# High halves of the output weights made one unit earlier on ScalarE, and another order of copies, mask and taps on VectorE

## The chip, the core and the metric

The kernel runs on one core of a Trainium2 chip. The metric is the device time of one execution in microseconds (us). The time before is the median of three runs. The engines are called TensorE (PE in the profile, PEld for its weight loads), VectorE (DVE), ScalarE (ACT), GpSimd (POOL) and SyncE (SP, which issues the DMAs).

## What is computed

One layer over 1024 positions of width 512: a state-space mixer, gated by a small feed-forward, with a residual. Cut to what matters (`xn` is the normalised input):

```
proj = xn @ in_proj_w.T
gate, hBC, dt = split(proj)                  # 8192, 8192 + 2*8*128, 128 columns
hBC = silu(conv1d(hBC, conv_w, 4 taps) + conv_b)
x, B, C = split(hBC)                         # 128 heads of 64; 8 groups of 128
dt = softplus(dt + dt_bias);  A_dt = -exp(A_log) * dt
# per chunk of 128 positions and head:
M = (C @ B.T) * exp(segment_sum(A_dt))       # lower triangle
Y = M @ (x * dt) + (C @ state_before) * exp(cumsum(A_dt))
state = decayed state + (B * decay).T @ (x * dt)
y = rmsnorm(Y + D * x) * norm_w * silu(gate)
s = y @ out_proj_w.T
out = x_in + s * silu(ffn(xn))
```

## The kernel before

**Tiles and units.** The 128 heads are worked in 8 groups (g) of two half groups of 8 heads. A group has 16 units: for each half group, its 8 chunks of 128 positions. The first and the last group are written out; the six between are one hardware loop. While the units of a group run, the kernel also makes the tiles of the half group after: x, B and C tiles (projection, 4 convolution taps, silu) and gate tiles (projection, silu). A fixed table, `PLAN`, says which tile is projected in which unit: x and gate tiles alternate in units 0 to 7, B in unit 8, C in unit 9, then the next half group's x and gate tiles, with x2 in unit 13 and x3 in unit 14.

**Precision by halves.** Each fp32 product on TensorE is three matmuls of fp32r halves: high by high, high by low, low by high. So the input weights (`w_hi`, `w_lo`), the gated output (`yg_hi`, `yg_lo`) and the output weights (`wo_hi`, `wo_lo`) each exist twice. The output weights are loaded once in a half group (`wo_raw`, 4 blocks of 512 columns, with `norm_w` as a column that scales them). ScalarE makes the four `wo_hi` (line 812), VectorE then the four `wo_lo` (line 1048: raw times norm minus high). GpSimd makes `w_lo` (line 602) and `yg_lo` (line 649).

**Order of the work.** Nothing is scheduled by a planner. Each engine has its own program, written by hand as a loop over units, and the engines meet by counting semaphores. Within an engine the order is that of the text, so an instruction that waits holds all that stand behind it. In unit u:

- TensorE: two halves of the projection of this unit's tile (24 matmuls on line 1220, into `pa`), the segment matmuls of unit u+1 between them (`p_seg`, line 1255), the chunk (16 matmuls on lines 1271 and 1275, into `p_y`), the chunk's own state (`p_st`, line 1287), the first half of the transposes of the tile made before (4 matmuls, line 1244, into `p_xb`), the out-projection of unit u-1 (12 matmuls on line 1220, into `p_out`), the second half of the transposes into the same bank, and a second tile's projection where there is one.
- VectorE: the taps of a second tile, if any; in units 1 and 9 `split_wo`; then for unit u+1 the decayed C (`eb`, line 1009, which waits for a DMA) and the clamp of `p_seg` (line 999); then for unit u the skip (line 1017), the gate (line 1042), the new state (`st`, line 1029); then the mask of unit u+1 (`m_t`, two instructions, line 989); then the copies of the transposed halves (`x_tm`, line 972; `b_nx`, line 976; for C `g_nx`, line 978), with the three taps of this unit's tile (line 960) between them; then the sum of the out-projection (`acc`, line 1035).
- ScalarE: the high half of the next input weights; the two halves of the tile from `pa`; in units 1 and 9 `split_wo` between them; `tap0`; the Exp table, two exponentials of `p_seg` (line 795), the Silu table; the square (line 805), `yg_hi` (line 800), which waits for the out-projection of unit u-1; the silu of this unit's tile (line 779, waits for VectorE's taps); the skip term (line 787), which SyncE stores.

The second half of the transposes may start only when VectorE's copy of the first half is done, since both use one bank of PSUM (the wait in `transpose_out`). The out-projection waits for the four `wo_lo`:

```
def project_out(U, wo_count):
    ge(pe, s_ylo, U + 1)
    ge(pe, s_wolo, wo_count)
    ge(pe, s_acc, U)
```

Of the kernel before, what the change touches and what calls it, by code (L numbers as in the profile page):

```python
# [26 lines left out]
C = L // P  # L27
# [88 lines left out]
def build(nc, hidden, w_in, w_out, dt_par, w_ffn, w_lr, bm_b, out):  # L116
    ctx = ExitStack()
    with ctx:
# [169 lines left out]
        def ge(eng, s, n):  # L288

            if isinstance(n, At):  # L290
                n = n.value()
            if not isinstance(n, int):
                eng.wait_ge(s, n)
            elif n > 0:
                eng.wait_ge(s, n)
# [11 lines left out]
        def is_last(g):  # L307
            return isinstance(g, int) and g == G - 1
# [10 lines left out]
        def conv_before(g, u):  # L319

            if u == 0 or (is_last(g) and u > C):
                return []
            return [t for t in tiles_of_unit(g, u - 1) if t.conv]
# [415 lines left out]
        def _(act):  # L739
# [57 lines left out]
            def y_hi(U):  # L797
                ge(act, s_yg, U + 1)
                ge(act, s_op, U)
                act.activation(yg_hi[:], yg[:], ACT.Copy).then_inc(s_yhi, 1)  # L800
# [6 lines left out]
            def split_wo(g, hg):  # L807

                ge(act, s_wo, At(g, 32, 16 * hg + 16))
                ge(act, s_op, unit(g, hg * C))  # L810
                for i in range(TH):
                    act.activation(wo_hi[:, i], wo_raw[:, i, 0:DIM], ACT.Copy,
                                   scale=wo_raw[:, i, DIM:DIM + 1]).then_inc(s_wohi, 1)
# [75 lines left out]
            def body(g):  # L889
                for u in range(UNITS):  # L890
                    U = unit(g, u)
                    now = made(g, u)
                    more = not (is_last(g) and u == UNITS - 1)
                    for t in early_split(g, u):
                        split_hi(t)
                    if now:
                        from_psum(now[0], 0)
                    if u % C == 1:
                        split_wo(g, u // C)
                    for t in late(g, u):  # L900
                        silu(t)
                    if now:
                        from_psum(now[0], 1)
                        if now[0].conv:
                            tap0(now[0])
                    if more:
                        act.preload_act_table(ACT.Exp)  # L907
                        seg_exp(g, u + 1)
                    if now:
                        act.preload_act_table(ACT.Silu)  # L910
                    for t in later_split(g, u):
                        split_hi(t)
                    square(g, u)
                    y_hi(U)
                    if now and now[0].conv:
                        silu(now[0])
                    for t in x_before(g, u):
                        skip_term(t, cv)
                    if is_last(g) and u > C:
                        act.preload_act_table(ACT.Silu)  # L920
                        ffn_silu(u - C - 1)
                    if is_last(g) and u in (C, C + 4):
                        split_ffn(u // (C + 4))
                    for t in now[1:]:
                        from_psum(t, 0)
                        from_psum(t, 1)
                        if t.conv:
                            tap0(t)
# [8 lines left out]
        def _(dve):  # L937
# [26 lines left out]
            def take_xb(t, b):  # L964

                ge(dve, s_xb, t.n.times(2) + (b + 1))
                cs = slice(4 * b, 4 * b + 4)
                if t.kind == "x":
                    hb = t.target % 2
                    if b == 0:  # L970
                        ge(dve, s_xdt, unit(t.g, (t.target - 1) * C))
                    ins = dve.tensor_copy(x_tm[:, hb, cs, t.i * P:(t.i + 1) * P], xb_bank(t, b))  # L972
                elif t.kind == "B":
                    if b == 0:
                        ge(dve, s_bc, At(t.g, 5, 5 if t.target else 0))
                    ins = dve.tensor_copy(b_nx[:, cs], xb_bank(t, b))
                else:
                    ins = dve.tensor_tensor(g_nx[:, cs], xb_bank(t, b),
                                            mask[:][:, None, :].to_broadcast([P, 4, P]), ALU.mult)
                ins.then_inc(s_xbv, 1)  # L980
# [38 lines left out]
            def next_state(g, u):  # L1019

                c = u % C
                if c < C - 1:
                    ge(dve, s_stm, leaves_state(g, u) + 1)
                    ge(dve, s_yd, unit(g, u))
                    if c == 0:
                        ins = dve.tensor_copy(st[:, 1], p_st[:])
                    else:
                        ge(dve, s_sdec, decays_state(g, u) + 1)
                        ins = dve.tensor_tensor(st[:, (u + 1) % 2], p_st[:], st_dec[:], ALU.add)
                    ins.then_inc(s_st, 1)  # L1030
# [132 lines left out]
            def body(g):  # L1163
                for u in range(UNITS):
                    U = unit(g, u)
                    now = made(g, u)
                    for t in late(g, u):
                        taps(t)
                    if u % C == 1:
                        split_wo(g, u // C)  # L1170
                    if not (is_last(g) and u == UNITS - 1):
                        decayed_c(g, u + 1)
                        clamp(g, u + 1)
                    add_skip(g, u)
                    gate_of(g, u)
                    next_state(g, u)
                    if u == UNITS - 1 and not is_last(g):
                        take_over(g_cur, g_nx, s_m, unit(g, UNITS).times(2), s_xbv, At(g, 20, 2 * (6 + 6)))
                        dve.wait_ge(s_bc, 5 * g + 6)
                    if not (is_last(g) and u == UNITS - 1):  # L1180
                        masked(g, u + 1)
                    before = conv_before(g, u)
                    for t in before:
                        take_xb(t, 0)
                    if now and now[0].conv:
                        taps(now[0])
                    for t in before:
                        take_xb(t, 1)
                    if not (is_first(g) and u == 0):
                        add_out((u - 1) % C, U - 1)  # L1190
                    if u == UNITS - 1 and not is_last(g):
                        take_halves(b_cur, b_nx, s_stm, leaves_state(g, UNITS), s_xbv, At(g, 20, 2 * (6 + 5)))
                        take_halves(c_cur, c_nx, s_cd, At(g, 2 * C - 2, 2 * C - 2), s_silu, At(g, 10, 6 + 6))
# [273 lines left out]
```

## Time and profile before

| what | value |
| --- | --- |
| median of 3 runs | 2016.69 us (2012.69 to 2017.70) |
| profiled execution, its own time | 2018.17 us |
| span, first to last instruction | 2016.5 us |
| mean granted TensorE clock | 0.954 |
| busy share: TensorE, VectorE, GpSimd, ScalarE | 89%, 70%, 60%, 58% |
| DMA, mean over the span | 131 GB/s |
| chain that ended last, by engine | PE 43%, DVE 20%, issue 10%, ACT 8%, DMA 4% |

The profile is of one execution. In its rows a line is that of the kernel, "out<-in" are the program's names, "xN" counts instructions that were put together, and what stands in brackets behind "<-" is how long the engine sat idle before and which instruction ended that. The granted clock is a share of full speed: 1.00 is 2.4 GHz and 0.50 is 1.2 GHz, and there is nothing between them but means. One group takes about 238 us, so the rows of one group stand for seven or eight places in the run. The rows below are of the fourth group and of the end of the third.

### The profile page before, as it was taken

Reading aid. Unit: us, or ns where it says so; the run is one execution under the profiler, and the core shown is the slowest. Engines: PE = TensorE matmul, PEld = TensorE weight load, DVE = VectorE, ACT = ScalarE, POOL = GpSimd, SP = SyncE. Lnnn points to the kernel's source line nnn. Section 1 sums busy time; section 2 is a strip of 40 time slices with the busy share of each in tenths; the row PEclk is TensorE's granted clock in tenths of the full one; section 3 lists DMA queues with packets and bytes.
Section 4 is the critical chain, followed back from the end, with each engine's and each line's share of the span. In section 5 each row is a group of like instructions: output and inputs, shape, how many; then the busy total and the mean of one; then the engine's idle time right before and its main releaser. Section 6 shows DMA issues by size and latency. Waiting matters only on the chain.

```text
span 2016.5 us, 33077 instructions
## 1 busy us (share of the span) xinstructions
PE 1801.6 (89%) x10246; PEld 1350.9 (67%) x10372; DVE 1403.7 (70%) x1590; ACT 1172.9 (58%) x1528; POOL 1204.1 (60%) x1238
## 2 busy tenths in 40 slices
PE   6778989998988989899898989989898899989896
PEld 5556766676766767667665767667676676767664
DVE  7667776777667785677857767567766778586744
ACT  4456665666646666466655566656564666565542
POOL 5336764676646666466745766457654667557653
PEclk9899999999989999899998999989999999999988
DMA  3334443443434444444443444444443444435331
GB/s 117 97 113 152 146 136 119 150 148 127 145 113 130 134 137 126 123 150 138 133 124 116 154 135 129 125 134 148 139 132 113 146 137 139 131 126 175 123 128 63
DMA packets 214931, 264.78 MB, mean 131 GB/s; under 512 B 17377, under 2 KB 153697, under 8 KB 214724
## 3 DMA queue, kind: packets, MB, share of 16 engines
q1 hardware_dynamic: 214724, 262.28, 40.9%
q8 instruction: 99, 1.62, 0.3%
q14 instruction: 108, 0.88, 0.1%
HBM read 190.01 MB, written 72.22 MB: 130 GB/s over the span
## 4 chain that ended last, share of the span: by engine, by line
PE 43%; DVE 20%; issue 10%; ACT 8%; DMA 4%; SPq 1%; DVEq 1%; ACTq 0%; POOL 0%
PE pa L1220 25%; DVE cv L960 8%; PE p_out L1220 4%; DVE m_t L989 4%; PE p_y L1271 3%; PE p_st L1287 3%; PE p_y L1275 3%; PE p_xb L1244 2%; DMA sgx_d<-cv 2%; ACT L907 2%; DVE x_tm L972 2%; ACT xT L779 1%; DVE eb L1009 1%; ACT sg_out L760 1%; PE p_xb L1220 1%
## 5 line engine op out<-in xcount | busy, mean ns | idle before, releaser
L1220 PE MATMUL pa<-xn_hi,w_hi 128*128 128x512 f32 x1160 | 504.4, 435 | 32.0 <-issue 18.3
L1220 PE MATMUL pa<-xn_lo,w_hi 128*128 128x512 f32 x1160 | 470.7, 406 | 0.0
L1220 PE MATMUL pa<-xn_hi,w_lo 128*128 128x512 f32 x1160 | 469.8, 405 | 0.0
L960 DVE SCALAR_TENSOR_TENSOR cv<-raw,w_par,cv 128x1023 f32<-128x1023 f32 (+2 forms) x240 | 374.2, 1559 | 69.1 <-ACT cv L769 60.6
L649 POOL TENSOR_TENSOR yg_lo<-yg,yg_hi 128x512 fp32r<-128x512 f32 x128 | 186.9, 1460 | 274.6 <-ACT yg_hi L800 274.3
L1009 DVE TENSOR_TENSOR eb<-eb,c_cur 128x1024 f32<-128x1024 f32 x112 | 169.3, 1512 | 252.5 <-DMA eb<-e_d 252.2
L602 POOL TENSOR_TENSOR w_lo<-w_raw,w_hi 128x512 fp32r<-128x512 f32 x144 | 194.7, 1352 | 240.8 <-DVE cv L960 143.5
L1220 PEld LDWEIGHTS pa<-xn_hi,w_hi 128*128 128x128 f32 x1160 | 228.4, 197 | 83.4 <-issue 27.9
L625 POOL TENSOR_TENSOR xdt<-x_tm,tm 128x512 f32<-128x512 f32 x128 | 146.9, 1147 | 227.2 <-PE p_y L1275 117.7
L1220 PE MATMUL p_out<-wo_hi,yg_hi 128*128 128x512 f32 x512 | 237.1, 463 | 48.2 <-DVE wo_lo L1048 42.0
L754 ACT ACTIVATE raw<-pa 128x512 f32<-128x512 f32 x160 | 94.1, 594 | 307.7 <-PE pa L1220 307.7
L1220 PEld LDWEIGHTS pa<-xn_hi,w_lo 128*128 128x128 f32 x1160 | 225.7, 195 | 55.8
L1220 PEld LDWEIGHTS pa<-xn_lo,w_hi 128*128 128x128 f32 x1160 | 226.8, 196 | 48.6 <-issue 0.2
L779 ACT ACTIVATE xT<-cv 128x1024 f32<-128x1024 f32 x72 | 76.3, 1060 | 248.8 <-DVE cv L960 245.3
L1220 PE MATMUL p_out<-wo_lo,yg_hi 128*128 128x512 f32 x512 | 210.1, 410 | 0.0
L1220 PE MATMUL p_out<-wo_hi,yg_lo 128*128 128x512 f32 x512 | 209.4, 409 | 0.0
L1271 PE MATMUL p_y<-m_t,xdt 128*64 128x128 f32 x2048 | 198.1, 280 | 1.6 <-issue 1.6
L989 DVE SCALAR_TENSOR_TENSOR m_t<-p_seg,g_cur 128x512 f32<-128x512 f32 x256 | 163.9, 681 | 22.0 <-ACT p_seg L795 20.7
L1275 PE MATMUL p_y<-eb,st 128*64 128x128 f32 x1792 | 174.8, 274 | 0.0
L1244 PE MATMUL p_xb<-ident,xT 128*128 128x128 f32 x556 | 92.7, 292 | 82.2 <-DVE x_tm L972 61.6
L795 ACT ACTIVATE p_seg<-p_seg 128x512 f32<-128x512 f32 x256 | 137.1, 580 | 47.5 <-DVE p_seg L999 46.3
L907 ACT ACT_TABLE_LOAD x127 | 162.9, 1283 | 2.2
(201 smaller groups left out, 3233.2 us busy)
## 6 DMA issues: line engine op xcount, KB each, us to landing
sgx_in<-sgx_d SPq DMA_DIRECT2D x128, 512.0 KB, 3.7
eb<-e_d SPq DMA_DIRECT2D x112, 512.0 KB, 4.6
w_raw<-w_in SPq DMA_DIRECT2D x145, 260.0 KB, 3.9
sgx_d<-sg_out SPq DMA_DIRECT2D x68, 512.0 KB, 3.8
sgx_d<-cv SPq DMA_DIRECT2D x60, 512.0 KB, 3.7
wo_raw<-w_out SPq DMA_DIRECT2D x16, 1032.0 KB, 8.2
acc<-hidden SPq DMA_DIRECT2D x4, 512.0 KB, 5.5
seg_r<-seg_d SPq DMA_DIRECT2D x128, 6.0 KB
```

The source lines that it names most:

```text
L602: pool.tensor_tensor(w_lo[:, t.slot].rearrange("p k n -> p (k n)"), w_raw[:, t.slot, 0:KD * P], w_hi[:, t.slot].rearrange("p k n -> p (k n ...
L625: pool.tensor_tensor(xdt[:], xv, bc(0), ALU.mult).then_inc(s_xdt, 1)
L649: pool.tensor_tensor(yg_lo[:], yg[:], yg_hi[:].bitcast(F32), ALU.subtract).then_inc(s_ylo, 1)
L795: act.activation(p_seg[:, b], p_seg[:, b], ACT.Exp).then_inc(s_exp, 1)
L907: act.preload_act_table(ACT.Exp)
L960: dve.scalar_tensor_tensor(out=cv[:, j:L], in0=raw[:, 0:L - j], scalar=w_par[:, t.slot, 3 - j:4 - j], in1=cv[:, j:L], op0=ALU.mult, op1=AL ...
L989: dve.scalar_tensor_tensor(out=m_t[:, b * 4:b * 4 + 4], in0=p_seg[:, b].rearrange("p (h l) -> p h l", h=4), scalar=1.0, in1=g_cur[:, u % C ...
L1009: dve.tensor_tensor(eb[:, u % 2], eb[:, u % 2], c_cur[:, c][:, None, :].to_broadcast([P, HH, P]), ALU.mult).then_inc(s_cd, 1)
L1220: ins = pe.matmul(out, a, b, start=first and i == 0, stop=last and i == n - 1)
L1244: ins = pe.transpose(bank[:, i], xT[:, c * P:(c + 1) * P], ident[:])
L1271: ins = pe.matmul(p_y[HD * j:HD * j + HD, t], xdt[:, 2 * t + j], m_t[:, 2 * t + j], start=True, stop=not c)
L1275: ins = pe.matmul(p_y[HD * j:HD * j + HD, t], st[:, u % 2, 2 * t + j], eb[:, u % 2, 2 * t + j], start=False, stop=True)
```

## The change

Two moves in the program text; no instruction is added, taken away or given other data.

1. ScalarE makes the four `wo_hi` in unit 0 (and 8) of a half group, behind `yg_hi` and ahead of the silu, and no longer in unit 1 (and 9) between the two halves of the tile.
2. VectorE copies the first transposed half ahead of the mask, the second half behind the mask, and only then makes the taps. Before, the order was mask, first half, taps, second half. In the last unit of a group the first half comes ahead of the copy of `g_cur` too.

```diff
@@ ScalarE, body of unit u
                     if now:
                         from_psum(now[0], 0)
-                    if u % C == 1:
-                        split_wo(g, u // C)
                     for t in late(g, u):
                         silu(t)
...
                     square(g, u)
                     y_hi(U)
+                    if u % C == 0:
+                        split_wo(g, u // C)
                     if now and now[0].conv:
                         silu(now[0])
@@ VectorE, body of unit u
                     next_state(g, u)
+                    before = conv_before(g, u)
+                    for t in before:
+                        take_xb(t, 0)
                     if u == UNITS - 1 and not is_last(g):
                         take_over(g_cur, g_nx, s_m, unit(g, UNITS).times(2), s_xbv, At(g, 20, 2 * (6 + 6)))
                         dve.wait_ge(s_bc, 5 * g + 6)
                     if not (is_last(g) and u == UNITS - 1):
                         masked(g, u + 1)
-                    before = conv_before(g, u)
                     for t in before:
-                        take_xb(t, 0)
+                        take_xb(t, 1)
                     if now and now[0].conv:
                         taps(now[0])
-                    for t in before:
-                        take_xb(t, 1)
                     if not (is_first(g) and u == 0):
                         add_out((u - 1) % C, U - 1)
```

What this moves on ScalarE, in units 0 and 1 of the first group, before (`yg_hi` is of unit 0, the first `sg_out` the first half of unit 1's gate tile):

```order
L805 ACTIVATE y<-sgx_in 128x512
L800 ACTIVATE yg_hi<-yg 128x512
L779 ACTIVATE xT<-cv 128x1024
L787 ACTIVATE cv<-xT,d_par 128x1024
L744 ACTIVATE w_hi<-w_raw 128x512
L760 ACTIVATE sg_out<-pa 128x512
L812 ACTIVATE wo_hi<-wo_raw 128x512 x4
L760 ACTIVATE sg_out<-pa 128x512
```

and of the change:

```order
L805 ACTIVATE y<-sgx_in 128x512
L800 ACTIVATE yg_hi<-yg 128x512
L812 ACTIVATE wo_hi<-wo_raw 128x512 x4
L779 ACTIVATE xT<-cv 128x1024
L787 ACTIVATE cv<-xT,d_par 128x1024
L744 ACTIVATE w_hi<-w_raw 128x512
L760 ACTIVATE sg_out<-pa 128x512 x2
```

The four `wo_hi` have moved ahead of the silu (`xT`), the skip term and the next weights' high half, and the two halves of the gate tile now follow each other.

On VectorE, unit 9, in which B is transposed and C gets its taps, before:

```order
L1029 TENSOR_TENSOR st<-p_st,st_dec 128x512
L989 SCALAR_TENSOR_TENSOR m_t<-p_seg,g_cur 128x512 x2
L976 COPY b_nx<-p_xb 128x512
L960 SCALAR_TENSOR_TENSOR cv<-raw,w_par,cv 128x1023
L960 SCALAR_TENSOR_TENSOR cv<-raw,w_par,cv 128x1022
L960 SCALAR_TENSOR_TENSOR cv<-raw,w_par,cv 128x1021
L976 COPY b_nx<-p_xb 128x512
L1035 TENSOR_TENSOR acc<-p_out,acc 128x512
```

and of the change:

```order
L1029 TENSOR_TENSOR st<-p_st,st_dec 128x512
L976 COPY b_nx<-p_xb 128x512
L989 SCALAR_TENSOR_TENSOR m_t<-p_seg,g_cur 128x512 x2
L976 COPY b_nx<-p_xb 128x512
L960 SCALAR_TENSOR_TENSOR cv<-raw,w_par,cv 128x1023
L960 SCALAR_TENSOR_TENSOR cv<-raw,w_par,cv 128x1022
L960 SCALAR_TENSOR_TENSOR cv<-raw,w_par,cv 128x1021
L1035 TENSOR_TENSOR acc<-p_out,acc 128x512
```

The first copy has passed the two masks, and the second has passed the three taps. Units 10 and 14 move in the same way, with `g_nx` and `x_tm`. In the units that transpose a tile but have no taps at that place (1, 3, 5, 7, 11, 12, 15) only the first copy and the mask have changed places. On TensorE, GpSimd and SyncE nothing is moved.

## Rows read from the trace of the kernel before

**Rows 1.** The page: span, and busy time of each engine.
```profile
span 2016.5 us, 33077 instructions
...
PE 1801.6 (89%) x10246; PEld 1350.9 (67%) x10372; DVE 1403.7 (70%) x1590; ACT 1172.9 (58%) x1528; POOL 1204.1 (60%) x1238
```

**Rows 2.** Waits: engine, line, releaser: us in total, times, longest.
```profile
DVE eb L1009 <- DMA eb<-e_d: 252.2, 63, 11.2
...
PE p_xb L1244 <- DVE x_tm L972: 61.6, 53, 3.2
...
DVE wo_lo L1048 <- ACT wo_hi L812: 43.2, 15, 4.0
PE p_out L1220 <- DVE wo_lo L1048: 42.0, 13, 5.9
...
PE p_xb L1244 <- DVE b_nx L976: 18.0, 7, 3.2
```

**Rows 3.** Timeline of ScalarE, units 0 and 1: start, us, instruction, [idle before].
```profile
852.21 0.61 ACT L800 ACTIVATE yg_hi<-yg 128x512 fp32r<-128x512 f32 x1
856.05 1.06 ACT L779 ACTIVATE xT<-cv 128x1024 f32<-128x1024 f32 x1 [3.22 <-DVE cv L960]
...
859.19 2.55 ACT L812 ACTIVATE wo_hi<-wo_raw 128x512 fp32r<-128x512 f32 x4
```

**Rows 4.** Timeline of VectorE, unit 1.
```profile
859.93 3.71 DVE L1048 SCALAR_TENSOR_TENSOR wo_lo<-wo_raw,wo_hi 128x512 fp32r<-128x512 f32 x4 [3.40 <-ACT wo_hi L812]
863.57 2.06 DVE L1009 TENSOR_TENSOR eb<-eb,c_cur 128x1024 f32<-128x1024 f32 x1
...
867.47 0.69 DVE L1029 TENSOR_TENSOR st<-p_st,st_dec 128x512 f32<-128x512 f32 x1
868.07 1.28 DVE L989 SCALAR_TENSOR_TENSOR m_t<-p_seg,g_cur 128x512 f32<-128x512 f32 x2
869.27 0.68 DVE L972 COPY x_tm<-p_xb 128x512 f32<-128x512 f32 x1
```

**Rows 5.** Timeline of TensorE, unit 1: first and second transposes, out-projection between them.
```profile
859.81 0.60 PE L1244 MATMUL p_xb<-ident,xT 128*128 128x128 f32 x4
863.70 0.80 PE L1220 MATMUL p_out<-wo_hi,yg_hi 128*128 128x512 f32 x1 [3.29 <-DVE wo_lo L1048]
...
868.56 0.63 PE L1220 MATMUL p_out<-wo_hi,yg_lo 128*128 128x512 f32 x1
870.00 0.66 PE L1244 MATMUL p_xb<-ident,xT 128*128 128x128 f32 x4 [0.82 <-DVE x_tm L972]
```

**Rows 6.** Stretches: us, busy PE, PEld, DVE, ACT, POOL; granted clock, DMA, GB/s.
```profile
818.40:821.80 3.40, 3.37 (x10) 2.89 (x11) 3.36 (x2) 1.00 (x2) 2.32 (x2) 0.50 0.41 98
...
862.80:869.60 6.80, 5.49 (x12) 3.80 (x12) 6.77 (x9) 4.02 (x6) 1.67 (x2) 0.50 0.26 79
...
975.40:978.80 3.40, 3.10 (x10) 2.61 (x11) 3.37 (x3) 0.10 (x1) 3.14 (x3) 0.50 0.72 220
```

**Rows 7.** The instructions of line 1048: ns shortest, median, longest.
```profile
L1048 DVE SCALAR_TENSOR_TENSOR wo_lo<-wo_raw,wo_hi x64: 737/771/1767, 151.8 to 1908.6; 128x512 fp32r<-128x512 f32 x64
```

**Rows 8.** Timeline of VectorE, unit 9.
```profile
964.93 4.41 DVE L1048 SCALAR_TENSOR_TENSOR wo_lo<-wo_raw,wo_hi 128x512 fp32r<-128x512 f32 x4 [2.22 <-ACT wo_hi L812]
...
974.96 0.68 DVE L976 COPY b_nx<-p_xb 128x512 f32<-128x512 f32 x1
```

**Rows 9.** Timeline of TensorE: second transposes of units 14 and 9.
```profile
818.43 1.11 PE L1244 MATMUL p_xb<-ident,xT 128*128 128x128 f32 x4 [2.80 <-DVE x_tm L972]
...
975.71 1.11 PE L1244 MATMUL p_xb<-ident,xT 128*128 128x128 f32 x4 [3.24 <-DVE b_nx L976]
```

**Rows 10.** Timeline of VectorE, unit 14: the mask.
```profile
816.48 1.29 DVE L989 SCALAR_TENSOR_TENSOR m_t<-p_seg,g_cur 128x512 f32<-128x512 f32 x2 [0.33 <-ACT p_seg L795]
```

**Rows 11.** Timelines of VectorE and TensorE, unit 10: taps, second transposes.
```profile
989.83 3.91 DVE L960 SCALAR_TENSOR_TENSOR cv<-raw,w_par,cv 128x1023 f32<-128x1023 f32 x3
...
990.34 0.83 PE L1242 MATMUL p_xb<-c_nx,xT 128*128 128x128 f32 x6
```

## The prediction

> **What bounds the kernel now.** I read the page first, then the list of waits, then one group of sixteen units in the timelines of TensorE, VectorE and ScalarE, and last the granted clock in short stretches. The page says that TensorE is busy for 89% of the span [rows 1]; the other engines have idle time of their own, so what counts is what TensorE waits for. The list of waits names three such things [rows 2]: the second half of the transposes waits for VectorE's copy of the first half (61.6 us over 53 waits for x tiles, 18.0 us over 7 for the B tile), and the out-projection waits for the low half of its weights, wo_lo (42.0 us, 13 times). The last one has a cause behind it: VectorE itself waited 43.2 us for ScalarE's wo_hi. Together they are 122 us, 6% of the span, and each repeats at the same unit of every group.
>
> The timelines show how. In unit 1 ScalarE has nothing to do for 3.22 us before the silu at 856.05, but makes the four wo_hi only at 859.19 [rows 3]. VectorE sits idle for 3.40 us until the first is there, then makes four wo_lo in 3.71 us [rows 4]. TensorE has its first half of transposes done at 860.41, and starts the out-projection at 863.70 after 3.29 us [rows 5]. After that wait the granted clock is 0.50 for 6.8 us, the lower of the two levels, and the twelve matmuls take 5.5 us, from 863.70 to 869.19; at the upper level, twice as fast, they would take some 2.8 us [rows 5, 6]. The same fall stands behind the waits of unit 14 (2.80 us) and unit 9 (3.24 us) [rows 6, 9].
>
> **The change part by part.** The sum is made against the profiled execution: 2018.2 us, with a span of 2016.5 [rows 1]; it lies 1.5 us above the median of the three runs, 2016.7.
>
> *wo_hi on ScalarE, moved.* In unit 0 (and 8) it now stands between yg_hi, which ends at 852.82, and the silu at 856.05. Its four instructions took 2.55 us, the wait there is 3.22 us [rows 3], so I cost it at nothing; the cover is 0.67 us larger than the work. With the cover gone altogether it would be 2.55 us at 16 places, 41 us, and it would then delay a silu. It waits for no new thing: yg_hi, one instruction ahead, already waits for the same out-projection, and the raw weights were loaded half a group earlier. No DMA moves.
>
> *(a) Unit 1, eight groups.* VectorE's 3.40 us of idle time goes, so wo_lo starts at 856.5. The four took 3.71 us here and 4.41 in unit 9 [rows 4, 8]; at the shortest, 0.74 each [rows 7], they take 3.0. I take the row of the place, 3.7: they end at 860.2, before the first transposes, so the out-projection starts at 860.4. VectorE's stretch from the end of wo_lo (863.64) to the end of the state add (868.16) is 4.5 us; then comes the copy of the first half, 0.68 us, now ahead of the mask. It ends at 865.4, and TensorE's second half starts there, not at 870.00: 4.6 us. The out-projection at the upper clock ends at 863.2, so a wait of some 2 us for the copy is left. 8 x 4.6 = 37 us; the ends are 8 x 3.3 = 26 (the wait alone) and 8 x 6.1 = 49 (wo_lo in 3.0, and eb in 1.2 where the row shows 2.06).
>
> *(b) Unit 9, seven groups* (the last group makes no tiles there). VectorE's wait of 2.22 us goes, and the copy b_nx stands ahead of the two masks (1.28 us): it starts 3.4 us earlier than 974.96 [rows 8], and so does TensorE's second half, at 975.71 after 3.24 us of waiting [rows 9]. The half clock behind it, 3.10 us of work in 3.4 us at 0.50 [rows 6], would go too, half of that: 1.6. Together 5.0. Against it stands unit 10, where the taps are now queued behind the copy of the second half: TensorE's second half there starts at 990.34, and the taps started at 989.83 [rows 11]. They must now wait for about 0.8 us of matmuls and a copy of 0.68, that is till 991.9, 2.1 us later. ScalarE's silu, the skip term, its store and GpSimd's weight split are queued behind those taps. I take 3.4 of the 5.0: 7 x 3.4 = 24 us; the ends are 7 x 1.3 = 9 and 7 x 5.0 = 35.
>
> *(c) Unit 14, seven groups.* The state add ends about 0.33 us before the mask's start at 816.48 [rows 10], so the copy can start at 816.1, where it stood behind both masks at 817.7. TensorE's wait falls from 2.80 us to 1.2 [rows 9]: 1.6 us. After a wait of 1.2 us I expect no fall of the clock: those in rows 6 all stand behind waits of 2.80 us and more [rows 5, 9]. 3.37 us of work at 0.50 [rows 6] gives 1.7 back. 7 x 3.3 = 23 us; without the clock 7 x 1.6 = 11. The taps of this unit start one mask-and-copy later, some 0.4 us, and TensorE's transposes of that tile follow a whole projection later, so I cost that at nothing; with no cover it is 7 x 0.4 = 3.
>
> *(d) The other copies.* Of the 61.6 us, 7 x 2.80 belong to unit 14 and 8 x 0.82 to unit 1, which leaves 35 us in small waits, in units 3, 5, 7, 12 and 15. Everywhere the copy comes up to 1.28 us earlier, the time of the two masks [rows 4]. The mask is delayed by one copy, 0.68 us, and who needs it is the chunk of the next unit, behind a whole projection: nothing. But in these units VectorE also waits for eb, 252.2 us over 63 waits [rows 2], and a loop that runs through that DMA does not shorten with TensorE. Between 0 and 35 I take half, 18 us.
>
> Sum: 37 + 24 + 23 + 18 = 102 us, so 2018.2 - 102 = 1916, and 1915 against the median. The ends of the terms give 46 us (1970) and 142 us (1875).
>
> **The rivals.**
> *Drawn-out wo_lo, 1942 us.* The pieces of wo_lo have a median of 0.77 us but a longest of 1.77 [rows 7], and the burst of unit 9, 4.41 us for four, must have held long ones [rows 8]. Moved to an earlier place, all four may meet GpSimd's work: 4 x 1.77 = 7.1 us, 3.4 more than in (a), 8 x 3.4 = 27 us off the gain. Against it: the median. The Trainium skill (SBUF — State Buffer, section "SBUF: two separate sides") states that VectorE and GpSimd share one pair of ports as an exclusive lock, and that an instruction with two SBUF inputs blocks for the whole of the other's; the trace agrees in kind, with 0.74 against 1.77 us.
>
> *Another loop takes over, about 1985 us.* eb is issued only after ScalarE's square of the unit before; VectorE then decays C, adds the skip, makes state, mask and taps, and ScalarE's silu and next square follow. If that loop is nearly as long as TensorE's, (b), (c) and (d) are taken back and only part of (a) stays: 30 us. For it speak the 252.2 us of VectorE on eb [rows 2]; against it that these waits end mostly before TensorE's own part.
>
> *All of it taken back*: the same loop is exactly as long in every unit, 2017 us. Speaks for it only that three engines are busy for 58 to 70% and wait for each other [rows 1].
>
> *Slower, about 2045 us.* In units 9, 10 and 14 the taps are now behind the second half, which TensorE does only after the out-projection. If VectorE waits there and the silu behind the taps becomes what TensorE's next transposes wait for, (b), (c) and (d) are void, since the wait only changes its name, and each of the 21 places loses from 2.1 us (unit 10, above) to 4.3 (with an out-projection's remaining part): 44 to 90 us, against 37 from (a). The middle is about +30. It decides from the point where the taps come later than the projection (twice the out-projection's matmuls, some 5.6 us) and the chunk that stand ahead of those transposes; a delay of 2.1 us does not reach it, which speaks against.
>
> **How the numbers follow.** The forecast has 0.66, the drawn-out wo_lo 0.08, the other loop 0.14, all taken back 0.05, slower 0.07. A measurement of this kernel can tell about 0.3%, 6 us, from no change. Faster is 0.66 + 0.08 + 0.14 = 0.88, the same 0.05, slower 0.07. The range runs from the better end of the terms, 1878, to 1975: it takes in the forecast's ends and the drawn-out wo_lo, and leaves out most of the other loop, no change and slower.
>
> **What would show it.** In the profile after, the row of TensorE waiting for wo_lo should be near 0 and VectorE's wait for wo_hi gone; if the out-projection still waits over 1 us in unit 1, (a) is wrong. The B tile's 18.0 us should fall below 14, the x tiles' 61.6 to about 40 (some 2 us in unit 1 are new). The clock should stay up behind units 1, 9 and 14, and the mean clock rise from 0.954; if it falls there still, (b) and (c) are over by the half. VectorE should show a new wait for the transposes ahead of its taps in unit 10, some 2 us. If ScalarE's silu waits for nothing in unit 0, the wo_hi are not covered. A time above 1975 would mean that waits of the same size turned up on TensorE under other names.

## The result, and the profile after

The changed kernel takes 1948.1 us (median of 4 runs, 1933.8 to 1950.4) against 2016.8 us: a ratio of 0.965, with a 95% interval of 0.961 to 0.970, 69 us less. The forecast was 1915 us in a range of 1878 to 1975. The profile below is of an execution of 1933.78 us, 13 us faster than any other of its kernel; a later profile of the same kernel, of 1951.31 us, shows the same waits (on wo_lo 31.0 us, on x tiles 25.5 us, on eb 312.8 us).

The span and the busy time of each engine, from the page of the kernel after:

```profile
span 1932.1 us, 33203 instructions
...
PE 1771.9 (92%) x10372; PEld 1336.4 (69%) x10372; DVE 1410.5 (73%) x1590; ACT 1170.0 (61%) x1528; POOL 1216.9 (63%) x1238
```

The 126 matmuls that this page has above the one of before [rows 1] are no new work: the trace of before lacks 126 records of the segment matmuls of line 1255 (130 there, 256 here). So TensorE's two busy times are not set against each other.

The mean granted clock rose from 0.954 to 0.969 in this execution and to 0.963 in the later one. The list of waits of the kernel after (us in total, times, longest), to be read beside [rows 2]:

```profile
DVE eb L1009 <- DMA eb<-e_d: 307.6, 67, 11.1
...
PE p_out L1220 <- DVE wo_lo L1048: 37.6, 12, 3.3
...
PE p_xb L1244 <- DVE x_tm L972: 19.5, 19, 2.3
...
DVE g_nx L978 <- PE p_xb L1242: 3.8, 7, 0.7
...
PE p_xb L1244 <- DVE b_nx L976: 2.1, 6, 0.7
```

VectorE's 43.2 us of waiting for wo_hi are gone from the list, and the copies cost TensorE 21.6 us where they cost 79.6. But TensorE's wait for wo_lo is hardly smaller, 37.6 us where it was 42.0, and VectorE's wait for eb has grown by 55 us. TensorE's three named waits together fell from 121.6 to 59.2 us, by 62, and to 57.6 in the later profile, by 64. That is near the 69 us of the result, but it is not a sum that closes, since the granted clock rose too.

Where wo_lo is late now shows in units 0 and 1 of a group. ScalarE, in its timeline of the kernel after (start, us, instruction, idle before):

```profile
1048.02 0.62 ACT L800 ACTIVATE yg_hi<-yg 128x512 fp32r<-128x512 f32 x1
1048.54 2.55 ACT L812 ACTIVATE wo_hi<-wo_raw 128x512 fp32r<-128x512 f32 x4
1053.39 1.06 ACT L779 ACTIVATE xT<-cv 128x1024 f32<-128x1024 f32 x1 [2.29 <-DVE cv L960]
```

The four wo_hi are covered as forecast: the silu behind them still waits 2.29 us for VectorE. VectorE, in the same stretch:

```profile
1043.16 1.30 DVE L1009 TENSOR_TENSOR eb<-eb,c_cur 128x1024 f32<-128x1024 f32 x1 [6.24 <-DMA eb<-e_d]
...
1048.10 5.18 DVE L960 SCALAR_TENSOR_TENSOR cv<-raw,w_par,cv 128x1023 f32<-128x1023 f32 x3
1053.20 0.68 DVE L1035 TENSOR_TENSOR acc<-p_out,acc 128x512 f32<-128x512 f32 x1
1053.80 4.66 DVE L1048 SCALAR_TENSOR_TENSOR wo_lo<-wo_raw,wo_hi 128x512 fp32r<-128x512 f32 x4
```

And TensorE:

```profile
1054.85 0.60 PE L1244 MATMUL p_xb<-ident,xT 128*128 128x128 f32 x4
1058.51 0.80 PE L1220 MATMUL p_out<-wo_hi,yg_hi 128*128 128x512 f32 x1 [3.06 <-DVE wo_lo L1048]
...
1062.69 0.40 PE L1220 MATMUL p_out<-wo_hi,yg_lo 128*128 128x512 f32 x1
1063.57 0.66 PE L1244 MATMUL p_xb<-ident,xT 128*128 128x128 f32 x4 [0.48 <-DVE x_tm L972]
```

VectorE now goes from its sum straight into wo_lo, with nothing to wait for. TensorE has come earlier against it: its first transposes end 2.1 us after that silu starts (1055.45 against 1053.39), where before they ended 4.4 us after (860.41 against 856.05) [rows 3, 5]. So the same wait of some 3 us comes back with another cause. What VectorE lost time on stands at the head of its rows: 6.24 us for eb. At the seven borders between groups this wait is 1.2 to 7.0 us, where the kernel before has 0.0 to 3.6. In unit 9 it is the same again (eb 6.29 us late in unit 8, wo_lo 3.29 us late in unit 9).

The granted clock behind these waits, in the stretches of units 1, 9 and 14 (columns as in [rows 6]):

```profile
1058.40:1063.00 4.60, 4.49 (x12) 3.33 (x12) 4.57 (x7) 2.75 (x5) 3.29 (x4) 0.63 0.74 212
934.40:939.00 4.60, 4.54 (x12) 3.11 (x12) 4.57 (x7) 3.03 (x5) 3.09 (x3) 0.63 0.22 61
1017.40:1021.00 3.60, 3.52 (x18) 2.78 (x18) 3.56 (x6) 2.67 (x4) 0.82 (x1) 1.00 0.01 2
```

Behind unit 14 the clock stays up, as forecast: the wait there fell from 2.80 us [rows 9] to 1.19, where the prediction had 1.2:

```profile
1017.48 0.66 PE L1244 MATMUL p_xb<-ident,xT 128*128 128x128 f32 x4 [1.19 <-DVE x_tm L972]
```

Behind units 1 and 9 it still falls.

What makes eb late is told by the chain of waits of the kernel after, across the border of two groups (start, us, what):

```profile
1019.22 1.20 DVE cv L960
1020.44 2.20 DVE cv L960
1022.67 1.65 DVE cv L960
1024.42 1.07 ACT xT L779
1025.51 1.16 ACT cv L787
1026.83 0.43 SPq L461
...
1028.04 0.05 SPq L303
1028.09 4.24 issue
1032.33 0.07 SPq L303
...
1032.75 4.51 DMA sgx_d<-sg_out
1037.65 0.37 SPq L472
1038.22 4.82 DMA eb<-e_d
```

The taps of unit 14 are made, ScalarE makes the silu and the skip term of that tile, SyncE stores it (L461), goes through the border of its loop (line 303 is the loop over groups; 4.24 us pass there), stores the last gate tile (L454), waits until that has landed, loads the gate of the next half group (L472), and only behind it issues the load of eb (L481), which takes 4.82 us to land at VectorE's row above. eb does not read what was stored. By this chain it is late because it stands behind the gate's load in SyncE's order; the experiments test that.

### The profile page after: what moved, and what is told of

It reads as the page before. It is cut to its first block, busy times and chain, and to the rows that moved or that the text cites. A ratio compares the mean times of both kernels' runs of the same rounds, so it can differ in the third digit from the quotient of the medians.

```text
span 1932.1 us, 33203 instructions
## 1 busy us (share of the span) xinstructions
PE 1771.9 (92%) x10372; PEld 1336.4 (69%) x10372; DVE 1410.5 (73%) x1590; ACT 1170.0 (61%) x1528; POOL 1216.9 (63%) x1238
## 4 chain that ended last, share of the span: by engine, by line
PE 44%; DVE 17%; DMA 9%; issue 9%; ACT 3%; POOL 2%; SPq 2%; DVEq 1%; ACTq 0%; POOLq 0%
PE pa L1220 20%; PE p_out L1220 9%; DVE cv L960 7%; DMA eb<-e_d 5%; DMA sgx_d<-sg_out 4%; PE p_st L1287 3%; PE p_y L1271 3%; DVE wo_lo L1048 3%; PE p_y L1275 3%; PE p_xb L1244 2%; PE p_seg L1255 1%; DVE m_t L989 1%; PE p_xb L1220 1%; DVE p_seg L999 1%; DVE sgx_in L1017 1%
## 5 line engine op out<-in xcount | busy, mean ns | idle before, releaser
L1220 PE MATMUL pa<-xn_hi,w_hi 128*128 128x512 f32 x1160 | 493.7, 426 | 30.4 <-issue 17.6
L1220 PE MATMUL pa<-xn_lo,w_hi 128*128 128x512 f32 x1160 | 462.2, 398 | 0.0
L1220 PE MATMUL pa<-xn_hi,w_lo 128*128 128x512 f32 x1160 | 462.1, 398 | 0.0
L602 POOL TENSOR_TENSOR w_lo<-w_raw,w_hi 128x512 fp32r<-128x512 f32 x144 | 199.4, 1385 | 243.9 <-DVE cv L960 143.8
L649 POOL TENSOR_TENSOR yg_lo<-yg,yg_hi 128x512 fp32r<-128x512 f32 x128 | 180.2, 1408 | 250.4 <-ACT yg_hi L800 250.4
L1220 PEld LDWEIGHTS pa<-xn_hi,w_hi 128*128 128x128 f32 x1160 | 221.9, 191 | 81.5 <-issue 27.1
L1220 PE MATMUL p_out<-wo_hi,yg_hi 128*128 128x512 f32 x512 | 238.0, 465 | 43.7 <-DVE wo_lo L1048 37.6
L1220 PEld LDWEIGHTS pa<-xn_hi,w_lo 128*128 128x128 f32 x1160 | 220.4, 190 | 53.7
L1220 PEld LDWEIGHTS pa<-xn_lo,w_hi 128*128 128x128 f32 x1160 | 221.0, 191 | 47.1 <-issue 0.2
L625 POOL TENSOR_TENSOR xdt<-x_tm,tm 128x512 f32<-128x512 f32 x128 | 140.6, 1099 | 146.9 <-PE p_y L1275 79.1
L1220 PEld LDWEIGHTS p_out<-wo_hi,yg_hi 128*128 128x128 f32 x512 | 102.1, 199 | 80.1 <-DVE wo_lo L1048 37.3
```

The lines of the kernel that those rows point to most:

```text
L602: pool.tensor_tensor(w_lo[:, t.slot].rearrange("p k n -> p (k n)"), w_raw[:, t.slot, 0:KD * P], w_hi[:, t.slot].rearrange("p k n -> p (k n ...
L625: pool.tensor_tensor(xdt[:], xv, bc(0), ALU.mult).then_inc(s_xdt, 1)
L649: pool.tensor_tensor(yg_lo[:], yg[:], yg_hi[:].bitcast(F32), ALU.subtract).then_inc(s_ylo, 1)
L1220: ins = pe.matmul(out, a, b, start=first and i == 0, stop=last and i == n - 1)
```

## The experiments

The first kernels take the change apart, and ask whether the wait for wo_lo is what keeps the time above the forecast. The next ask what makes wo_lo late: that it is made more slowly (the drawn-out rival), or that VectorE is held by the chain through SyncE and eb (another loop), so that part of each gain is given back in the next units 1 and 9. The last ask whether the corrections add up. Each kernel was timed in 3 rounds beside the kernel before; ratios are to the kernel before on the same chip.

| kernel | us | ratio (95%) |
| --- | --- | --- |
| changed | 1948.1 | 0.965 (0.961 to 0.970) |
| changed, timed again later | 1951.4 | 0.966 (0.962 to 0.969) |
| wo_hi move alone | 1984.3 | 0.984 (0.980 to 0.988) |
| VectorE's order alone | 1972.9 | 0.978 (0.973 to 0.982) |
| one wo_lo instead of four | 1900.3 | 0.941 (0.937 to 0.945) |
| taps before the second copy | 1926.3 | 0.954 (0.950 to 0.958) |
| the same in unit 14 alone | 1928.4 | 0.957 (0.954 to 0.960) |
| unit 14 wholly in the old order | 1941.4 | 0.964 (0.961 to 0.967) |
| eb ahead of the gate | 1904.5 | 0.946 (0.943 to 0.948) |
| eb first in the unit | 1904.6 | 0.945 (0.942 to 0.948) |
| eb ahead of the gate, taps before the second copy | 1902.2 | 0.942 (0.938 to 0.945) |
| eb first in the unit, taps before the second copy | 1891.1 | 0.937 (0.933 to 0.942) |
| kernel before, eb ahead of the gate | 2015.2 | 0.999 (0.996 to 1.001) |

**The two halves of the change.** First the kernel before with only ScalarE's move:

```diff
-                    if u % C == 1:
-                        split_wo(g, u // C)
...
                     y_hi(U)
+                    if u % C == 0:
+                        split_wo(g, u // C)
```

> Only the wo_hi move; VectorE's order as before. Theory 1 (TensorE's wait for wo_lo now comes from VectorE being late by itself, after eb, the taps and wo_lo beside GpSimd, and the gain came mostly from the order of the copies): VectorE's 43 us of waiting for wo_hi goes, TensorE's wait for wo_lo falls to below 15 us since TensorE is not yet ahead of VectorE here, the x_tm and b_nx waits stay at some 70 to 90 us; time 1985 to 2005. Rival A (the two moves are worth their own sums independently, wo_hi about 37 us): 1980. Rival B (wo_hi was never on the path): 2013 to 2020, wait for wo_lo unchanged at 42.

It took 1984.3 us, 34 less than the kernel before beside it (2018.6): just under the expected 1985 to 2005, and nearer to the 1980 of rival A. The wait for wo_lo fell to 8.5 us, and the waits for the copies grew, with the B tile's 23.0 us to 97.2, more than the 70 to 90 expected:

```profile
PE p_xb L1244 <- DVE x_tm L972: 74.2, 53, 3.5
...
PE p_out L1220 <- DVE wo_lo L1048: 8.5, 4, 3.2
```

So alone the move removes that wait almost wholly, and it is in the whole change that it returns. Then the changed kernel with ScalarE's move undone:

```diff
+                    if u % C == 1:
+                        split_wo(g, u // C)
...
-                    if u % C == 0:
-                        split_wo(g, u // C)
```

> Only VectorE's new order; wo_hi in units 1 and 9 as before. Theory 1: the x_tm and b_nx waits fall from 80 to some 20 to 30 us, the wait for wo_lo rises above 42 (45 to 70); time 1960 to 1985. Rival A: the change's 69 us less 37, so 1985. Rival B: the whole gain, 1948.

It took 1972.9 us, 46 less than the kernel before beside it. Its copies cost TensorE 13.9 us (x tiles 11.1, B tile 2.8; 20 to 30 were expected), and its wait for wo_lo rose to 65.3. The parts add up to 80 us and make 69 together, a difference that the intervals do not resolve. The waits show it more clearly: ScalarE's move brings the wait for wo_lo to 8.5 us when TensorE is otherwise left alone, and only to 37.6 beside VectorE's order, which by itself raises it from 42.0 to 65.3. VectorE's order makes TensorE early against VectorE, and part of that comes out as the wait for wo_lo.

**One wo_lo instead of four.** This leaves out work: VectorE makes only the first of the four low halves, and TensorE uses that one for all four blocks.

```diff
-                for i in range(TH):
-                    ge(dve, s_wohi, At(g, 2 * TH, hg * TH + i + 1))
...
+                ge(dve, s_wohi, At(g, 2 * TH, hg * TH + TH))
...
-                ps = [(y[:, i], w[:, i]) for i in range(TH)
+                ps = [(y[:, i], w[:, 0 if w is wo_lo else i]) for i in range(TH)
```

> The change, with one wo_lo block made in each half group in place of four, and TensorE using that block for all four (the other three blocks' low halves are left out of the output). Takes 3 VectorE instructions of 0.74 to 1.75 us away ahead of the out-projection. Theory 1 (VectorE reaches and leaves wo_lo late): TensorE's wait for wo_lo falls from 37.6 to under 10 us and the clock falls behind it go; part of it comes back as a wait for the copy; time 1905 to 1930. Rival (TensorE is held by the eb loop as a whole, so that any wait taken away comes back under another name): 1940 to 1950.

It took 1900.3 us, 48 less than the changed kernel, below the expected 1905 and far from the 1940 to 1950 of the rival, and the wait for wo_lo left the list. That wait, the clock behind it and the shorter work of VectorE are thus worth some 48 us, more than the 37.6 of the wait. It does not tell why wo_lo is late, since it also frees VectorE of three instructions at 16 places.

**The order of SyncE's loads.** The changed kernel, with eb's load ahead of the gate's:

```diff
-                    load_gate(g, u)
                     if not (is_last(g) and u + 1 == UNITS):
                         load_eb(g, u + 1)
+                    load_gate(g, u)
```

> The change, with SyncE's load of eb ahead of its load of the gate in every unit (the gate's load waits in units 0 and 8 for the stores of the half group to land and in all for ScalarE's square; eb needs neither). Theory 2 (at the group's border VectorE's eb comes by a chain of SyncE: store, landing, gate's load, eb's load; TensorE has become early there, so its gains in units 14 and 15 come back as the wait for wo_lo in unit 1): eb comes 1 to 6 us earlier in units 0 and 8, TensorE's wait for wo_lo falls from 37.6 to below 20, time 1900 to 1935. Rival (the wait for wo_lo is the length of wo_lo itself beside GpSimd): the wait stays at 33 to 40, time 1940 to 1950.

It took 1904.5 us: 44 less than the changed kernel (40 by the two ratios), with no compute engine's program touched. Its waits:

```profile
DVE eb L1009 <- DMA eb<-e_d: 158.5, 44, 10.2
...
PE p_out L1220 <- DVE wo_lo L1048: 7.5, 3, 3.2
```

and at the same place of the program, SyncE:

```profile
1013.57 0.41 SPq L454 DMA_DIRECT2D sgx_d<-sg_out  x1
...
1016.68 0.47 SPq L481 DMA_DIRECT2D eb<-e_d  x1
1018.19 0.36 SPq L472 DMA_DIRECT2D sgx_in<-sgx_d  x1
```

VectorE and TensorE there:

```profile
1020.73 1.23 DVE L1009 TENSOR_TENSOR eb<-eb,c_cur 128x1024 f32<-128x1024 f32 x1 [2.67 <-DMA eb<-e_d]
...
1032.13 3.92 DVE L1048 SCALAR_TENSOR_TENSOR wo_lo<-wo_raw,wo_hi 128x512 fp32r<-128x512 f32 x4
```

```profile
1035.48 0.60 PE L1244 MATMUL p_xb<-ident,xT 128*128 128x128 f32 x4
1036.11 0.50 PE L1220 MATMUL p_out<-wo_hi,yg_hi 128*128 128x512 f32 x1
```

eb goes out 3.1 us behind the gate's store instead of 5.5, VectorE waits 2.67 us instead of 6.24, and the out-projection starts with no wait. So it was eb's place on SyncE that made wo_lo late. The edit moves eb in every unit, so it does not price the border by itself.

The list of waits does not show the whole gain. Against the later profile of the changed kernel (1951.31 us) this execution (1904.19 us) is 47 us shorter. TensorE's three named waits give only 14 of them (57.6 to 43.7 us, since its wait for the B tile's copy came back, 16.0 us where it was 1.1), and 24 come from its busy time (1781.9 to 1758.3 us for the same matmuls), with the mean granted clock up from 0.963 to 0.976. The same edit on the kernel before shows that the loop binds only after the change:

> The kernel before (not the change), with eb loaded ahead of the gate. Theory 2 (the chain to eb binds only once TensorE has become early by the change): 2000 to 2017, at most 15 us. Rival (that chain held the kernel before as well, and loading eb early is worth its 44 us with or without the change): 1970 to 1980.

It took 2015.2 us over 10 runs, a ratio of 0.999 (0.996 to 1.001). VectorE's wait for eb fell there too, from 252.2 to 125.5 us, and nothing came of it: wo_lo had to wait for wo_hi anyway, 44.9 us in all, and most of the rest VectorE now waited for TensorE's segment matmuls (133.0 us where it was 46.2).

With eb's load moved further up, ahead of the stores and all other loads of the unit:

```diff
                 for u in range(UNITS):
+                    if not (is_last(g) and u + 1 == UNITS):
+                        load_eb(g, u + 1)
...
                     load_gate(g, u)
-                    if not (is_last(g) and u + 1 == UNITS):
-                        load_eb(g, u + 1)
```

> The change, with SyncE's load of eb as the first thing of its unit, ahead of the gate tile's store too. Theory 2: as with the load ahead of the gate alone, and 4 us more at the border and some 8 us earlier in unit 14: VectorE's waits for eb fall from 308 us to below 150, time 1880 to 1925. Rival (eb's wait only covers a wait for TensorE): VectorE's waits move to the skip's, time 1940 to 1950.

It took 1904.6 us. The list of waits shows the limit of reading time from a sum of waits:

```profile
DVE p_seg L999 <- PE p_seg L1255: 180.2, 58, 6.8
DVE sgx_in L1017 <- PE p_y L1275: 82.0, 89, 1.2
...
DVE eb L1009 <- DMA eb<-e_d: 12.6, 14, 3.2
```

Another 146 us of waiting for eb are gone against the changed kernel with eb ahead of the gate, at no gain. Some 133 of them came back as waits for TensorE: for its segment matmuls 180.2 us where it was 66.8, for its chunk 82.0 where it was 62.7. VectorE would have waited for TensorE there in any case, as the rival had it for this part (though not for its time of 1940 to 1950), and eb's wait only covered that.

**The taps.** The changed kernel, with the taps put back ahead of the second copy, in all units:

```diff
-                    for t in before:
-                        take_xb(t, 1)
                     if now and now[0].conv:
                         taps(now[0])
+                    for t in before:
+                        take_xb(t, 1)
```

> The change, but with the taps ahead of the second copy again (only the first copy passes the mask). Theory 1 with the give-back in unit 10 as I costed it (2.1 us at 7 places, little at units 9 and 14): 1933 to 1945, 3 to 15 us under the change. Rival (the second copy ahead of the taps is worth something, since add and next group's xdt wait for it): 1950 to 1960.

It took 1926.3 us, 22 less than the changed kernel and below the expected 1933. To find which unit does it, the same in unit 14 alone:

```diff
-                    for t in before:
-                        take_xb(t, 1)
+                    if u != 14:
+                        for t in before:
+                            take_xb(t, 1)
                     if now and now[0].conv:
                         taps(now[0])
+                    if u == 14:
+                        for t in before:
+                            take_xb(t, 1)
```

> The change, with the taps ahead of the second copy in unit 14 alone. Theory 2 (the 22 us that all three places gave come from unit 14, whose taps begin the chain taps, silu, skip, store, SyncE's border, eb): 1922 to 1932, as with all three. Rival (my term: unit 10, 2.1 us at 7 places, unit 14 nothing): 1943 to 1950.

It took 1928.4 us: nearly all of the 22 us come from unit 14, 2.8 us at each of 7 places, and units 9 and 10 make 2 us, within the intervals. The order of unit 14 wholly as before the change (mask, first copy, taps, second copy; the others as changed):

```diff
+                    if u != 14:
                         for t in before:
                             take_xb(t, 0)
...
+                    if u == 14:
+                        for t in before:
+                            take_xb(t, 0)
...
+                    if u == 14:
+                        for t in before:
+                            take_xb(t, 1)
```

> The change, with unit 14 alone in the order of before (mask, first copy, taps, second copy). Theory 2 (what TensorE gains in unit 14 is taken back in unit 1): TensorE's wait for the copy returns in unit 14 (2.8 us, 7 places), its wait for wo_lo in unit 1 falls by about as much, time within 5 us of the kernel with only the taps of unit 14 moved, so 1920 to 1935. My prediction's term (c), 11 to 23 us kept: 11 to 23 us above that kernel.

It took 1941.4 us, 13 more than the kernel with only the taps of unit 14 moved, from which it differs only by the first copy behind the mask in unit 14: outside theory 2, and in what term (c) had. Its waits, beside 25.1 us for x tiles and 34.9 for wo_lo in that kernel:

```profile
PE p_xb L1252 <- DVE x_tm L972: 42.8, 25, 3.1
...
PE p_out L1228 <- DVE wo_lo L1048: 26.7, 10, 3.3
```

The copy's move takes 17.7 us of waiting for x tiles away, and 8.2 come back as the wait for wo_lo, less than the "as much" of theory 2 (two profiles of one kernel, the changed one, already differ by 6.6 us in that wait). So that copy's move is worth 13 us, at most partly taken back in unit 1, and the taps' move costs 20 or more: in unit 14 the change as a whole brings nothing (1948.1 and 1951.4 with it, 1941.4 without, intervals that overlap).

**The best of both.** Taps back ahead of the second copy and eb ahead of the gate:

> The change with both: eb loaded ahead of the gate, and the taps ahead of the second copy. Theory 2: the taps of unit 14 still begin the chain to the next group's eb, so it gains again, less than the 22 us it gave alone since eb has a shorter chain: 1885 to 1900. Rival (with eb early VectorE is no longer late, so the order of taps and copy is worth nothing): 1901 to 1908.

It took 1902.2 us, outside the 1885 to 1900 that were expected and in the 1901 to 1908 of the rival, against 1904.5 with eb alone: the taps' 22 us are not there a second time. The wait for eb is 176.3 us instead of 158.5, which fits a VectorE that came earlier and waited longer for eb. With eb first in the unit:

> The change with eb loaded first in the unit and the taps ahead of the second copy. Theory 2: VectorE's waits for eb stay below 30 us, and the time is that of the kernel with eb ahead of the gate and the taps ahead, within 6 us: 1885 to 1900. Rival (VectorE's wait for eb is what bounds it): 10 us or more below that kernel.

It took 1891.1 us (1887.1 to 1900.7), the best of all, 6.3% below the kernel before and 3% below the changed one. That is in the expected 1885 to 1900, but 11 us below the kernel with eb ahead of the gate and the taps, as the rival had it and not the within 6 us of theory 2; the intervals of the two overlap. Beside the 1904.6 us of eb first in the unit alone the taps' order brings some 13 us here, with intervals that barely part (0.9422 to 0.9477 and 0.9328 to 0.9419). With eb's wait at 15.8 us little is left that could swallow this gain; that reading rests on the waits alone. Last, the changed kernel was timed once more beside these, for their comparison:

> The changed kernel once more, for a second profile of it beside the others. Any theory: 1945 to 1951, the groups 1 to 6 at 225 to 231 us each.

It took 1951.4 us, at the upper edge of what was expected.

## Why the prediction was right, and where it was not

**Right.** The kernel is faster, and inside the range. VectorE's wait for wo_hi was the cause of (a) in the kernel before: with the move alone 33.5 of TensorE's 42.0 us of waiting for wo_lo go. wo_hi is covered in unit 0. The first copy ahead of the mask does what (c) says: 2.80 us become 1.19, and the clock stays up; undoing it in unit 14 costs 13 us, near the 11 of (c) without the clock and short of the 23 in the sum. The B tile's wait fell to 2.1 us (forecast: below 14) and the x tiles' to 19.5 (about 40): term (d) took half of the small waits, and more than that went.

**Wrong: (a), and with it the clock in (b).** The prediction gave its own test, that (a) is wrong if the out-projection still waits over 1 us in unit 1. It waits 3.06 us, and 3.29 in unit 9, with the clock at a mean of 0.63 for 4.6 us behind each. The step that failed is "They end at 860.2, before the first transposes, so the out-projection starts at 860.4": VectorE was moved earlier by what it no longer waits for, while TensorE was left where the rows of before had it. But (b), (c) and (d) bring TensorE to unit 1 earlier in every half group, and VectorE cannot follow, since its units 0 and 8 start with eb. Taking the wait away was worth 48 us (one wo_lo, with VectorE's work for three more saved) and 44 us (eb ahead of the gate). Either would bring the kernel to some 1902 us, a little below the forecast of 1915.

**Luck.** That the time still lies inside the range is in part luck. Even the slow end of the range counted 26 us for (a), and TensorE's wait for wo_lo fell by 4.4 us in all. What made up for it is that the waits for the copies fell by 58 us, where the forecast's signs had some 26. (The fast end of the range, 1878, is also not the 1875 that its terms give; nothing hangs on that.)

**The rivals.** "Another loop takes over" named this mechanism, but had the loop start at ScalarE's square, and it priced the result at 1985 us, as if all of (b), (c) and (d) were taken back. The chain shows another entry at the borders of the half groups, SyncE's wait for the stores to land, and only a part is taken back. The drawn-out wo_lo is there too: the four took 4.66 us in place of 3.71 [rows 4], and the median of one went from 771 ns [rows 7] to 940.

```profile
L1048 DVE SCALAR_TENSOR_TENSOR wo_lo<-wo_raw,wo_hi x64: 736/940/1759, 150.0 to 1827.0; 128x512 fp32r<-128x512 f32 x64
```

That is 1 us of the 3.06. Over the whole run the 64 pieces keep VectorE busy for 72.5 us where it was 65.5, so the lengthening is 7 us, against 37.6 of waiting. With eb ahead of the gate they take 64.7 us, 8 less, though the median is still 942 ns, and the wait falls by 30. So the rival can be a part of the wait, and not the main one.

**Wrong: the taps, in both places.** In unit 10 I took 1.6 us off for the taps' wait, 11 us in 7 groups. VectorE's new wait there is 0.54 us (3.8 us over 7 in the list), not 2.1, since TensorE is early, and undoing it in units 9 and 10 is not worth a measurable time. In unit 14 I costed the later taps at nothing, 3 us with no cover, because TensorE needs that tile only a projection later. They cost 20 us. TensorE's transposes were the wrong reader to look at; the silu, the skip term and the store behind those taps are the head of the chain that loads eb.

**Open.** The taps of unit 14 stand behind one more copy, which takes 0.68 us, and that costs 2.8 us a group. The chain of the kernel with only these taps moved, at the same place, shows that the taps themselves take less time there:

```profile
1015.85 1.20 DVE cv L960
1017.07 1.30 DVE cv L960
1018.39 2.20 DVE cv L960
```

From the first one's start to the last one's end they take 4.82 us there and 5.17 in the changed kernel, at each of the 7 places within 0.02, so with the earlier start the silu behind them comes some 0.9 us earlier. Why that grows to 2.8 was not found; the fall of the clock behind a longer wait for wo_lo may be a part. That the chain through the store carries it was read from the trace, and the run with eb ahead of the gate, where the taps' order brings 2 us, agrees. The pair with eb first in the unit does not: eb is hardly waited for there (12.6 and 15.8 us), and the taps' order in all units still brings some 13 us. So the taps may have another path as well, which no run here shows. The 15 us between the fastest execution of the changed kernel and its others are not explained either.

## What to carry to other kernels

A wait that is removed on the engine that bounds a kernel makes that engine early against all the others, so the gains of several places do not add up until it is asked what feeds the earliest of them, and by how much that is late. SyncE issues its loads in the order of its program, so a load can be late by the wait of the load ahead of it: here one that needs nothing of that store stood behind one that waits for the store to land, at no cost before the change and at some 40 us after it. A long wait in a list can also be mere cover: 146 us of waiting for eb went without any gain, since VectorE waited for TensorE in their place. Where an instruction is put later, follow each reader of its result to the end, the stores too, and not only the bounding engine.

## What the runs showed of the hardware

The length of a wo_lo goes with what GpSimd does beside it. In the burst at 1053.80 the pieces start at 1053.80, 1054.60, 1056.05 and 1056.71, so they follow each other by 0.80, 1.45 and 0.66 us, and the last ends at 1058.46, 1.75 us after it began. GpSimd's timeline in the same stretch:

```profile
1053.67 0.46 POOL L638 TENSOR_TENSOR ssq<-ssq,y 128x128 f32<-128x128 f32 x1
1054.08 1.49 POOL L644 TENSOR_TENSOR st_dec<-st,tm 128x512 f32<-128x512 f32 x1
1056.39 1.52 POOL L602 TENSOR_TENSOR w_lo<-w_raw,w_hi 128x512 fp32r<-128x512 f32 x1 [0.81 <-ACT w_hi L744]
```

The second and the fourth piece run beside st_dec and w_lo; the third, which starts in the gap between them, is the short one. The Trainium skill (SBUF — State Buffer, section "SBUF: two separate sides") states that an instruction of VectorE with two SBUF inputs and one of GpSimd that reads SBUF hold their shared ports by turns, each for the whole of its length; the trace agrees in kind, with 1.45 and 1.75 us beside GpSimd's work and 0.66 in the gap.

The clock fell behind waits of 3.06 us (unit 1) and 3.29 us (unit 9), and it fell before the change behind 2.80 us [rows 6, 9]; behind 1.19 us it did not, nor, in the kernel before, behind the out-projection's wait of 2.73 us in unit 9 (1.00 from 969.0 to 972.6). In unit 1 the stretch behind it, 4.6 us at a mean of 0.63, loses by an estimate from these figures some 1.7 us (4.6 x 0.37) beside the 3.06 that were waited, so a list of waits alone undervalues such a wait.
